# First expert layer of a two-layer transformer: 128-row tiles, rows standing, up weights kept in SBUF

### What does this kernel compute?

```python
def _L0_ffn_ref(x, router_w, Wg, Wu, Wd):      # x: (16, 100, 256), Wg, Wu: (8, 688, 256), Wd: (8, 256, 688)
    xf = x.reshape(-1, Hh)
    logits = xf @ router_w.T
    top_vals, top_idx = jax.lax.top_k(logits, TOPK)          # TOPK = 2
    top_w = jax.nn.softmax(top_vals, axis=-1)
    combine = jnp.sum(jax.nn.one_hot(top_idx, E, dtype=xf.dtype) * top_w[..., None], axis=1)
    out = jnp.zeros_like(xf)
    for e in range(E):                                        # E = 8
        h = jax.nn.silu(xf @ Wg[e].T) * (xf @ Wu[e].T)
        y = h @ Wd[e].T
        out = out + combine[:, e:e + 1] * y
    return out.reshape(B, S, Hh)
...
x = x + _L0_xattn_ref(_layernorm(x, axis=-1), ctx_512, ...)
x = x + _L0_ffn_ref(_layernorm(x, axis=-1), L0_ffn_router_w, L0_ffn_Wg, L0_ffn_Wu, L0_ffn_Wd)
x = x + _L1_xattn_ref(_layernorm(x, axis=-1), ctx_512, ...)
x = x + _L1_ffn_ref(_layernorm(x, axis=-1), ...)
return x
```

### What was edited?

The tiles get 128 rows instead of 256, and there are (3200 + 8 * 127) // 128 = 32 of them. The rows now stand: in the up product the rows' parts are the stationary operand and the weights the moving one, 348 columns at a time (half of gate or up), and the hidden values lie with the rows on the partitions; PE transposes them (6 blocks of 116 columns) before the down product. The down product is one f32 matmul for each of the 6 groups, with weights as they come from HBM; hidden values and down weights are no longer split. The up weights of all 8 experts have a place of their own in SBUF and are fetched once, 5 of them during the dispatch and 3 after it; `known` counts those that have landed. ACT and DVE read a tile's expert number and split its up weights out of that place for each tile, in four pieces, into one buffer. The down weights are fetched for each tile into three buffers, as 112 rows and 4 rows. `Dispatch` keeps its normalised rows and one table in the place of the last three experts. The diff, with the removed lines of the bodies left out where they are those of the kernel above:

```diff
@@ -1393,44 +1400,62 @@
 class GatedWeights:
 
 
-    BUFS, NU, TR, NT = 2, 2, 116, 6
+
+    BUFS, NU, TR, NT = 3, 2, 116, 6
+    EARLY, BEFORE_ROWS = 5, 2
+    SPLIT_AT = TR // 16 * 16
...
+        self.up = fixed(ctx, nc, "m0_up", [P, E0, KD, self.NU, self.TR * self.NT])
         self.stage_d = [fixed(ctx, nc, f"m0_stage_d{u}", [self.TR, self.NT, D]) for u in range(self.BUFS)]
+        self.landed = [core.sem(f"m0_landed{e}") for e in range(E0)]
+        self.known = core.sem("m0_known")
         self.down_in = [core.sem(f"m0_down_in{u}") for u in range(self.BUFS)]
+        flat = self.up[:].rearrange("p e k n i -> p (e k n i)")
+        per_expert = KD * self.NU * self.TR * self.NT
+        at = E0 * per_expert
+
+        def place(parts, cols):
+            nonlocal at
+            at -= cols
+            assert at >= self.EARLY * per_expert
+            return flat[0:parts, at:at + cols]
+
+        self.rows = place(S, B * D).rearrange("p (b d) -> p b d", b=B)
+        self.places = place(S, B * P).bitcast(BF16).rearrange("p (m i) -> p m i", m=2 * B)
+        self.back = flat[0:S, 0:B * 2 * D].rearrange("p (b n d) -> p b n d", b=B, n=2)
+
+    def load_up(self, sp, e):
+        sp.dma_start(self.up[:, e].rearrange("p k n i -> p (k n i)"),
+                     self.dram["m0_up"][e].rearrange("p k n i -> p (k n i)")).then_inc(self.landed[e], 16)
+
+    def announce(self, sp, e):
+        sp.wait_ge(self.landed[e], 16)
+        sp.sem_inc(self.known, 1)
+
+    def load_down(self, sp, tile_expert, k):
+        e = bass.ds(sp.value_load(tile_expert[0:1, k:k + 1], min_val=0, max_val=E0 - 1), 1)
+        u = k % self.BUFS
+        for rows in (slice(0, self.SPLIT_AT), slice(self.SPLIT_AT, self.TR)):
+            sp.dma_start(self.stage_d[u][rows].rearrange("p t d -> p (t d)"),
+                         self.dram["m0_down"][e, rows].rearrange("o p t d -> p (o t d)")).then_inc(self.down_in[u], 16)
...
+    BUFS = 3
...
@@ -1441,18 +1466,22 @@
         weights = GatedWeights(core, ctx, dram)
         rows = GatedRows(core, ctx)
         with ExitStack() as stage:
-            d = Dispatch(core, ctx, stage, dram, "m0_", X, ident, E0, TOK, False, normed)
+            d = Dispatch(core, ctx, stage, dram, "m0_", X, ident, E0, TOK0, False, normed,
+                         (weights.rows, None, weights.places))
             latents = CausalLatents(core, stage, dram)
             with nc.Block() as block:
 
                 @block.sync
                 def _(sp):
                     latents.load(sp)
-                    d.sync(sp)
+                    d.tables(sp)
+                    for e in range(weights.BEFORE_ROWS):
+                        weights.load_up(sp, e)
+                    d.store_rows(sp)
+                    for e in range(weights.BEFORE_ROWS, weights.EARLY):
+                        weights.load_up(sp, e)
                     sp.wait_ge(d.experts_known, 1)
-                    e = weights.expert_of(sp, d.tile_expert, 0)
-                    weights.load_up(sp, e, 0)
-                    weights.load_down(sp, e, 0)
+                    weights.load_down(sp, d.tile_expert, 0)
                     sp.wait_ge(d.rows_stored, 16)
...
+    tag, U, PARTS = "e0_", 2, 2
+    PT, PC = NT // PARTS, TR * NT // PARTS
+    UB, TB, XB, YB = 0, NU * PARTS, NU * PARTS + PARTS, NU * PARTS + PARTS + 1
+        UW, known, back = weights.up, weights.known, weights.back
+        stage_d, down_in = weights.stage_d, weights.down_in
+        UH, UL = (fixed(ctx, nc, tag + name, [P, KD, NU, TR * NT], F32R) for name in ("UH", "UL"))
+        xh = [fixed(ctx, nc, f"{tag}xh{u}", [P, KD, TOK0], F32R) for u in range(U)]
+        xl = [fixed(ctx, nc, f"{tag}xl{u}", [P, KD, TOK0], F32R) for u in range(U)]
+        ys = [fixed(ctx, nc, f"{tag}ys{u}", [P, D]) for u in range(U)]
+        G = fixed(ctx, nc, tag + "G", [TOK0, PC])
+        HF = fixed(ctx, nc, tag + "HF", [TOK0, PARTS, PC])
+        HT = fixed(ctx, nc, tag + "HT", [TR, NT, TOK0])
...
+        def part_of(c):
+            return slice(c * PC, (c + 1) * PC)
+
+        def expert_of(eng, k):
+            return eng.value_load(d.tile_expert[0:1, k:k + 1], min_val=0, max_val=E0 - 1)
+
+        def whole_part(e, i):
+
+            return UW[:, bass.ds(e, 1), i % KD, :, part_of(i // KD)].rearrange("p o n i -> p (o n) i")
+
+        def split_part(W, i):
+            return W[:, i % KD, :, part_of(i // KD)]
...
+                for k in range(1, BUFS):
+                    weights.load_down(sp, d.tile_expert, k)
+                for e in range(weights.EARLY, E0):
+                    weights.load_up(sp, e)
+                for e in range(E0):
+                    weights.announce(sp, e)
+                for k in range(BUFS, tiles):
+                    sp.wait_ge(down_done, (k - BUFS + 1) * PARTS)
+                    weights.load_down(sp, d.tile_expert, k)
+                    if k == 2 * BUFS:
                         causal.load(sp)
                 for u, s in enumerate(stored):
...
+                def up(k, c):
+                    pe.wait_ge(xl_ready, k + 1)
+                    pe.wait_ge(ul_ready, k * UPS + (c + 1) * KD)
+                    if k >= 1:
+                        pe.wait_ge(h_ready, (k - 1) * PARTS + c + 1)
+                    u = k % U
                     for n in range(NU):
+                        last = split_products(nc, psum[UB + c * NU + n][:, 0:PC],
+                                              [(xh[u][:, q, :], xl[u][:, q, :], UH[:, q, n, part_of(c)], UL[:, q, n, part_of(c)])
                                                for q in range(KD)])
                     last.then_inc(up_ready, 1)
 
+                def turn_hidden(k, c):
+                    pe.wait_ge(h_ready, k * PARTS + c + 1)
+                    if k >= 1:
+                        pe.wait_ge(ht_ready, (k - 1) * PARTS + c + 1)
+                    for t in range(PT):
+                        last = nc.tensor.transpose(psum[TB + c][0:TR, t * TOK0:(t + 1) * TOK0], HF[:, c, t * TR:(t + 1) * TR], ident[:, :])
+                    last.then_inc(hid_turned, 1)
+
+                def down(k, c):
+                    pe.wait_ge(ht_ready, k * PARTS + c + 1)
+                    if c == 0:
+                        pe.wait_ge(down_in[k % BUFS], k // BUFS * 32 + 32)
+                        if k >= 1:
+                            pe.wait_ge(y_done, k)
+                    for t in range(c * PT, (c + 1) * PT):
+                        last = nc.tensor.matmul(psum[YB][:, 0:D], HT[:, t, :], stage_d[k % BUFS][:, t, :], start=t == 0, stop=t == NT - 1)
                     last.then_inc(down_done, 1)
 
                 turn(0)
+                for k in range(tiles):
+                    up(k, 0)
+                    if k >= 1:
+                        turn_hidden(k - 1, 1)
+                        down(k - 1, 0)
+                    if k + 1 < tiles:
+                        turn(k + 1)
+                    up(k, 1)
+                    if k >= 1:
+                        down(k - 1, 1)
+                    turn_hidden(k, 0)
+                k = tiles - 1
+                turn_hidden(k, 1)
+                down(k, 0)
+                down(k, 1)
 
             @block.scalar
             def _(act):
+                def rows_high(k):
                     act.wait_ge(turned, k + 1)
+                    if k >= U:
+                        act.wait_ge(up_ready, (k - U + 1) * PARTS)
+                    nc.scalar.activation(xh[k % U][:], psum[XB][:, 0:KD * TOK0].rearrange("p (k t) -> p k t", k=KD),
                                          ACT.Copy).then_inc(xh_ready, 1)
 
+                def weights_high(k, i, e):
+                    if i == 0:
+                        act.wait_ge(known, e + 1)
+                    if k >= 1 and i % KD == 0:
+                        act.wait_ge(up_ready, (k - 1) * PARTS + i // KD + 1)
+                    nc.scalar.activation(split_part(UH, i), whole_part(e, i), ACT.Copy).then_inc(w_hi, 1)
+
+                def gate(k, c):
+                    act.wait_ge(up_ready, k * PARTS + c + 1)
+                    if k or c:
+                        act.wait_ge(h_ready, k * PARTS + c)
+                    nc.scalar.activation(G[:], psum[UB + c * NU][:, 0:PC], ACT.Silu).then_inc(g_ready, 1)
+
+                def hidden_out(k, c):
+                    act.wait_ge(hid_turned, k * PARTS + c + 1)
+                    if k >= 1:
+                        act.wait_ge(down_done, (k - 1) * PARTS + c + 1)
+                    nc.scalar.activation(HT[:, c * PT:(c + 1) * PT, :].rearrange("p t n -> p (t n)"),
+                                         psum[TB + c][0:TR, 0:PT * TOK0], ACT.Copy).then_inc(ht_ready, 1)
+
+                e = expert_of(act, 0)
+                for i in range(UPS):
+                    weights_high(0, i, e)
+                    if i == KD - 1:
+                        rows_high(0)
+                for k in range(tiles):
+                    following = k + 1 < tiles
```

(167 more changed lines are left out.)

77 lines of the change are left out of this document (1 added, 76 removed).

### What did one profiled run look like?

One profiled execution on the slowest core, in us unless ns is written; L12 is line 12 of the kernel. 1 busy time (PEld: TensorE's weight loads), 2 busy tenths in 40 slices (PEclk: granted clock), 3 DMA queues, 4 the chain that ended last, 5 costly groups with the idle time before them and its releaser, 6 DMA issues. The chain is left out here.

```text
span 1882.5 us, 29054 instructions
## 1 busy us (share of the span) xinstructions
PE 1668.8 (89%) x9602; PEld 1163.0 (62%) x9602; DVE 1283.6 (68%) x2381; ACT 763.4 (41%) x1996; POOL 930.2 (49%) x815
## 2 busy tenths in 40 slices
PE   5999978999999999999999968899999289978890
PEld 4677744555555556555555644899999267755780
DVE  5688767777777777877777545687777756665333
ACT  3100103444444444444444423566665156642220
POOL 0477747777777788887775530232331000000536
PEclk9999978999999999999999986899999599988895
DMA  6434352212222222122220002765662420000343
GB/s 192 131 69 97 68 143 79 71 56 66 76 76 76 76 76 63 49 76 76 76 72 10 14 23 93 202 206 191 197 192 95 156 57 0 0 12 28 110 116 105
DMA packets 92020, 168.14 MB, mean 89 GB/s; under 512 B 45729, under 2 KB 70533, under 8 KB 87085
## 3 DMA queue, kind: packets, MB, share of 16 engines
q1 hardware_dynamic: 84077, 147.41, 26.6%
q0 software_dynamic: 7808, 19.02, 3.8%
HBM read 134.91 MB, written 29.53 MB: 87 GB/s over the span
## 5 line engine op out<-in xcount | busy, mean ns | idle before, releaser
L896 ACT ACTIVATE R<-banks 128x400 f32<-128x400 f32 x768 | 326.6, 510 | 318.1 <-PE banks L930 317.3
L712 DVE TENSOR_REDUCE PM<-banks 128x2 f32<-128x964 f32 x320 | 360.9, 1133 | 137.3 <-PE banks L689 137.2
L750 POOL TENSOR_TENSOR EA<-EA,R 128x400 f32<-128x400 f32 x288 | 306.1, 1063 | 118.8 <-ACT R L896 105.4
L930 PE MATMUL banks<-QS,KH 128*128 128x400 f32 x768 | 288.9, 376 | 2.6 <-DMA QB<-ML 2.6
L930 PE MATMUL banks<-QB,KB 128*128 128x400 f32 x768 | 265.6, 346 | 0.0
L730 DVE TENSOR_TENSOR banks<-banks,R 128x400 f32<-128x400 f32 x320 | 183.8, 574 | 27.9 <-ACT R L896 26.7
L539 POOL TENSOR_TENSOR arena<-arena 96x400 f32<-96x400 f32 x128 | 141.4, 1125 | 116.4 <-DVE arena L514 116.1
L182 PE MATMUL banks<-e_xh,e_split 128*116 128x256 f32 x960 | 194.5, 286 | 3.9 <-DVE e_xl L1702 3.9
L940 PE MATMUL banks<-R,KV 128*64 128x400 f32 x960 | 187.5, 512 | 0.0
L930 PEld LDWEIGHTS banks<-QS,KH 128*128 128x128 f32 x768 | 145.2, 189 | 54.7 <-issue 38.4
L689 PE MATMUL banks<-KH,QS 64*128 64x482 f32 x320 | 160.4, 502 | 17.2 <-DVE PM L712 7.7
(11 more groups left out here) (285 smaller groups left out, 3452.2 us busy)
## 6 DMA issues: line engine op xcount, KB each, us to landing
m_stage_u<-in_m_up SPq DMA_DIRECT2D x20, 1392.0 KB
arena<-in_ctx_T SPq DMA_DIRECT2D x16, 1444.0 KB, 6.2
m_stage_d<-in_m_down SPq DMA_DIRECT2D x20, 696.0 KB
QS<-queries SPq DMA_DIRECT2D x16, 800.0 KB, 6.6
queries<-q_out_h SPq DMA_DIRECT2D x64, 100.0 KB, 2.4
queries<-q_out_l SPq DMA_DIRECT2D x64, 100.0 KB, 2.4
QB<-queries SPq DMA_DIRECT2D x16, 400.0 KB, 8.4
arena<-recips SPq DMA_DIRECT2D x32, 200.0 KB
```

Of the source, the lines that this page charges most:

```text
L712: nc.vector.tensor_reduce(PM[:, 2 * i:2 * i + n], banks[:, k:k + n, 0:KW], AX.X, ALU.max).then_inc(red_done, 1)
L750: nc.gpsimd.tensor_tensor(out, first, tile_of(n, 1), ALU.add).then_inc(odd_sum, 1)
L896: nc.scalar.activation(tile_of(n, o), psum[ring_bank(score_tile(b, n, o))][:, 0:CH], ACT.Exp).then_inc(exp_done, 1)
L930: last = nc.tensor.matmul(out, lhs[r][:, keys], heads[:, o], start=lhs is KH, stop=lhs is KB)
```

### How fast was the old version?

| | before |
|---|---|
| median of 3 runs | 1885.24 us (1881.94 to 1885.46) |
| profiled execution | 1884.27 us, span 1882.5 us |
| mean granted TensorE clock | 0.932 of full speed |
| PE busy | 1668.8 us, 89% of the span |
| PEld busy | 1163.0 us, 62% |
| DVE busy | 1283.6 us, 68% |
| ACT busy | 763.4 us, 41% |
| POOL busy | 930.2 us, 49% |
| HBM read, written | 134.91 MB, 29.53 MB |
| transfers of stage_u, stage_d | 20 of 1392 KB, 20 of 696 KB |

### What happened to the run time?

| | before | after |
|---|---|---|
| median | 1883.59 us (4 runs, 1881.78 to 1885.46) | 1838.41 us (4 runs, 1837.43 to 1841.5) |
| profiled span | 1882.5 us | 1835.6 us |
| first up product to last copy of sums | 1178.56 to 1464.28, 285.7 us | 1181.28 to 1418.34, 237.1 us |
| TensorE busy, idle between these two | 273.2, 12.6 us | 236.6, 0.5 us |

A forecast was written before the change was run, and what follows sets the result against it. TensorE was taken to bound the stage: 7.5 us a tile, 7.8 with register loads and hand-overs, 250 us for 32 tiles against 286, 36 us less. The forecast was 1852 us, 1834 to 1876.

The forecast's parts named there:

- TensorE bounds the stage, before and after: Changed stage before: TensorE busy 99.34 of its middle 100 us, VectorE 76.36, ScalarE 62.55; after, TensorE still the longest.
- Cost of a tile on TensorE: Per 128-row tile: 24 up products 3.9 us, six down products 2.6, eight transposes 0.9; 7.5 us, 240 in all.
- ScalarE and VectorE just under it: Per new tile: ScalarE's copies, gates and moves 5.4 us; VectorE's subtractions and products 5.1 us, close to TensorE's 7.5.
- The round through the single buffer of split weights: Split halves of up weights: 5.3 us round beside 1.9 us of products, 7.2 us; without overlap 9.4 us a tile.
- register loads and hand-overs: Allowance on each new tile's TensorE time of 7.5 us, taking it to 7.8 us.
- the forecast 250: Whole changed stage: 32 tiles at 7.8 us take 250 us, 36 us less than the 286 before.
- The weight transfers hide behind TensorE, so moving fewer bytes gives nothing by itself.: Weight loads in the stage before: hidden behind TensorE's 14.3 us a tile, so fewer bytes alone gain nothing.
- A start 1 to 2 us earlier: Start of the stage: up weights there early and split in halves save 1 to 2 us.
- The down load of tile 3 late behind all up weights: First tiles: tile 3's down load, queued behind all up weights, may cost the start's 1 to 2 us or more.
- The 1884 - 36 of the sum: Whole kernel: time before less the 36 us that the stage was forecast to lose.

### Why was the prediction right?

The prediction was 1852 us, 1834 to 1876; measured were 1838.41 against 1883.59 before. The main cause is the number of rows that go through TensorE, the engine that bounds the stage: 32 tiles of 128 rows are 4096, 20 tiles of 256 were 5120. With the changed kernel at 40 tiles, 5120 rows, the time was 1895.5 us, no faster than before; with the kernel before at 16 tiles, 4096 rows, it was 1828.9 us, 53 us less. Fewer rows pay only while TensorE keeps its clock and its pace: the old structure with 128-row tiles, also 4096 rows, took 2182.3 us.

- **TensorE bounds the stage, before and after.** It held in the main: from the first up product to the last copy of sums TensorE was busy 273.2 of 285.7 us before and 236.6 of 237.1 after. Before, 12.1 of the 12.6 us of idle time are waits for parts of hidden values, which came late after ScalarE's waits for down weights; the 99.3 of 100 us that the prediction read are those of 1200 to 1300 us, and from 1300 to 1400 us it was 96.5.
- **Cost of a tile on TensorE, forecast 7.5 us from products scaled by their columns.** It measured 7.30: 24 up products at 0.166 us with change-overs (forecast 0.165), six f32 down products at 0.43 us (0.43), transposes 0.7 us (0.9). The spacing of products does not follow the columns alone: 256 columns take 0.12 us and 348 columns 0.158, while the columns divided by 2.4 GHz are 0.107 and 0.145. The Trainium skill, "TensorE: Matmul & The Clock Gate", section "Back-to-back issue gap", says that in a stream of weight loads and products the spacing is set by both. The trace fits that; that it is the weight loads no run here shows.
- **ScalarE and VectorE just under it, 5.4 and 5.1 us a tile.** They measured 4.8 and 5.0 us (65.6 and 69.0 of 100 us, times 7.3). The round through the single buffer of split weights fits: TensorE did not wait for it once from 1200 to 1400 us. The 0.3 us a tile that was added for register loads and hand-overs did not exist. With the TensorE sum it put the tile at 7.8 us instead of 7.30, 16 us too much over 32 tiles: this is the term that was mis-sized. Filling and emptying the stage, for which the sum had nothing, took 3.5 us (237.1 - 32 x 7.30), so the stage came out 12.5 us under the forecast 250.
- **"The weight transfers hide behind TensorE, so moving fewer bytes gives nothing by itself."** This step was wrong, and it did not enter the sum, which goes by TensorE's work in the new tiles. Before, ScalarE waited 7.1 us for down weights in the first tiles, TensorE stood idle 6.1 us, and from 1195 to 1205 us its granted clock was 0.68 and 0.64; from 1205 to 1465 us ScalarE waited another 18.7 us for down weights and TensorE 6.0. After, TensorE was idle 0.5 us in the whole stage, so 12 of the stage's 49 us are such idle time. With the up weights fetched again for every tile from the fourth on, at 298 to 321 GB/s, the stage took 11.6 us more, 9.1 of it idle time of TensorE against 0.5, though the kernel as a whole took only 5 us more (1843.5 us). Which part of the change took the pause out of the first tiles was not separated by a run.
- **A start 1 to 2 us earlier.** It went the other way. From the first transposes of a tile's rows to the first up product it was 5.0 us before (1173.55 to 1178.56) and 8.2 after (1173.12 to 1181.28). The up weights lay there, but ScalarE waited 5.5 us for their announcement, which SyncE sent after it had issued the down loads of two tiles and three up loads. With the announcement put first it was 4.0 us, so the forecast gain of about 1 us was there to be had.
- **The down load of tile 3 late behind all up weights.** It cost nothing: TensorE is busy for all of 1190 to 1300 us. The 1884 - 36 of the sum is 1848; the other 4 us of the forecast are presumably this load less the gain at the start. In their place stand a first product 2.7 us later than before and, behind the stage, 1.0 us less. With the 12.5 us of the stage this makes up the 14 us between forecast and measurement.

What the rest of the change does for 128 rows at full clock: up products cheaper (24 x 0.166 = 4.0 us against 36 x 0.12 = 4.3), down products dearer (2.6 against 18 x 0.12 = 2.2), and 6 transposes more. In the traces that is 7.30 against 6.63 us where TensorE does not wait, 21 us over 32 tiles, of which the idle time that went away gives 12 back. The runs at equal numbers of rows put what is left at 10 to 13 us. It is still needed: the old structure with 128-row tiles took 2182.3 us, its products streamed only 128 columns and TensorE's granted clock stayed at 0.50; with each product of that kernel streaming its rows twice, 256 columns, the clock was 0.91 to 0.98 and the time 2017.4 us.

### What carries over to other kernels?

Where a worst case fixes the number of tiles, halving the tile cuts padding: count the rows that go through the bounding engine first, before the operations taken off the others. Then see that the products stay wide: let the small side (the tile's rows) be stationary and stream the weights, here 348 columns a product instead of 128. Read the start of a stage and its pace apart, since they have different limits, and read the pace over the whole stage: here TensorE was idle 0.7 us from 1200 to 1300 us before the change, and 5.1 us in the next 150.

### What did the runs show of the hardware that was not expected?

TensorE's granted clock stayed at 0.50 (1.2 GHz) with the engine busy all the time. In the old structure with 128-row tiles, whose up products stream 128 columns, it was at 0.50 before the stage began (1160 to 1178 us, TensorE busy 13.0 of 18 us) and in every stretch up to the stage's end 587 us later, with TensorE busy 100 of 100 us from 1200 to 1700 us. With the same number of products and weight loads and 256 columns each, the clock was 0.91 to 0.98 from 1200 to 1600 us, although that run had pauses of 8 to 18 us in 100, and the kernel was 165 us faster (2017.4 against 2182.3 us). The Trainium skill, "TensorE: Matmul & The Clock Gate", Part 1, "What's actually happening", says that activity releases the throttle. Here an engine that the profile shows as busy without a break was not released, and one with pauses was; where the two differ, the measurement decides.

A product of 128 columns did not take half of one of 256 even at the same clock: at 0.50, 0.195 us from start to start, where the 256-column down products between them took 0.215.
